# Graph attention on one core: three of a group's twelve gathers wait for the landing of an earlier one, and a group of gathers begins on target scores

**Profiler page.** How to read it: one execution, slowest core, us unless ns; L and a number is a source line. 1 busy time by engine, 2 the same in 40 slices (tenths; PEclk the granted TensorE clock), 3 DMA queues, 4 the chain that set the end, 5 groups by cost and what they waited for, 6 DMA issues and landing times.

```text
span 1114.2 us, 14947 instructions
## 1 busy us (share of the span) xinstructions
PE 949.9 (85%) x5195; PEld 820.9 (74%) x5195; DVE 788.3 (71%) x1394; ACT 508.3 (46%) x1016; POOL 378.1 (34%) x408
## 2 busy tenths in 40 slices
PE   0997879888889888778555589999999999999996
PEld 0776667767777777667444378899887989898996
DVE  6787678888988888888988846585555555555553
ACT  1200143444344344354331256656645666666663
POOL 0044777776767667676666000000000000000000
PEclk9997998999999989999877679999999999999999
DMA  7332444444344444344375000000000000000012
GB/s 220 105 109 73 135 138 132 128 138 134 112 128 131 119 115 133 106 129 125 112 230 154 30 29 1 1 1 1 29 1 29 1 29 1 29 1 1 1 39 78
DMA packets 51371, 89.34 MB, mean 80 GB/s; under 512 B 10454, under 2 KB 34346, under 8 KB 51277
## 3 DMA queue, kind: packets, MB, share of 16 engines
q0 software_dynamic: 18768, 52.88, 17.2%
q1 hardware_dynamic: 32509, 35.27, 10.0%
HBM read 81.42 MB, written 6.68 MB: 79 GB/s over the span
## 4 chain that ended last, share of the span: by engine, by line
PE 45%; DVE 35%; issue 8%; ACT 7%; POOL 2%; DMA 1%; DVEq 1%; ACTq 0%; SPq 0%; POOLq 0%
PE bank L888 12%; PE bank L890 12%; PE bank L889 12%; DVE G L1218 8%; DVE U L1326 8%; ACT junk L506 4%; PE bank L698 2%; DVE sums L1224 2%; PE bank L727 2%; DVE oh L1206 2%; POOL G L444 2%; DVE bank L1327 2%; DVE U L1323 2%; DVE ksum L1322 1%; PE bank L955 1%
## 5 line engine op out<-in xcount | busy, mean ns | idle before, releaser
L444 POOL DMA_INDIRECT G<-projected_rows,src_l x391 | 374.7, 958 | 228.5 <-issue 114.8
L1489 DVE TENSOR_TENSOR hil<-hid,hil 128x1024 fp32r<-128x1024 f32 (+2 forms) x112 | 122.0, 1089 | 202.3 <-ACT hil L639 202.2
L631 ACT ACTIVATE hid<-bank,faff 128x512 f32<-128x512 f32 (+2 forms) x224 | 158.9, 723 | 152.1 <-PE bank L890 150.1
L768 PE MATMUL bank<-G,oh 128*128 128x264 f32 x782 | 194.7, 409 | 38.3 <-DVE G L1218 37.3
L768 PEld LDWEIGHTS bank<-G,oh 128*128 128x128 f32 x782 | 155.7, 202 | 73.1 <-DVE G L1218 45.2
L888 PE MATMUL bank<-ew,hil 128*128 128x256 f32 (+1 forms) x400 | 113.6, 284 | 1.5 <-DVE feat_rows L1501 1.5
L889 PE MATMUL bank<-ew,hil 128*128 128x256 f32 (+1 forms) x400 | 113.2, 283 | 0.0
L890 PE MATMUL bank<-ew,hil 128*128 128x256 f32 (+1 forms) x400 | 113.0, 283 | 0.0
L639 ACT CAST hil<-hid 128x1024 fp32r<-128x1024 f32 (+2 forms) x112 | 105.3, 940 | 9.8 <-ACT hid L631 0.4
L1218 DVE TENSOR_TENSOR G<-G,bank 128x3072 f32<-128x3072 f32 (+1 forms) x33 | 109.1, 3306 | 0.0
L888 PE MATMUL bank<-frh,ew 128*128 128x512 f32 (+2 forms) x224 | 85.7, 383 | 9.9 <-DVE frl L1465 9.9
(11 more groups left out here) (292 smaller groups left out, 1640.6 us busy)
## 6 DMA issues: line engine op xcount, KB each, us to landing
dstb<-targets SPq DMA_DIRECT2D x32, 384.0 KB, 3.7
G<-projected_rows,src_l POOLq DMA_INDIRECT x391, 2.8
projected_rows<-sums SPq DMA_DIRECT2D x25, 132.0 KB, 2.7
x_in<-in_x SPq DMA_DIRECT2D x3, 1024.0 KB, 8.4
U<-in_x SPq DMA_DIRECT2D x24, 128.0 KB, 3.8
out<-feat_rows SPq DMA_DIRECT2D x24, 128.0 KB
TT<-in_W SPq DMA_DIRECT2D x8, 256.0 KB, 2.9
wqkv<-in_W SPq DMA_DIRECT2D x8, 256.0 KB, 3.0
```

The costliest lines, as they stand in the source:

```text
L444: g.indirect_dma_start(out=G[slot][:, c, :], out_offset=None, in_=table[:, :], in_offset=bass.IndirectOffsetOnAxis(ap=src_l[:, grp, c:c + ...
L631: A.activation(hid[layer][:, m, 0:cols], bank[2 * layer + m][:, 0:cols], ACT.Relu, bias=faff[:, 2 * layer + 1, j:j + 1], scale=faff[:, 2 * ...
L768: ins = T.matmul(b_seg[g % 2][:, 0:ROW], oh[g % 2][:, c, :], G[g % SLOTS][:, c, :], start=(c == 0), stop=(c == ch - 1))
L1489: V.tensor_tensor(hidl[layer][par][:, :, 0:cols], hid[layer][:, :, 0:cols], hidh[layer][par][:, :, 0:cols].bitcast(F32), ALU.subtract).the ...
```

**Timings so far.**

| | before |
|---|---|
| median of 3 runs | 1117.91 us |
| the profiled execution's own time | 1116.09 us |
| its span | 1114.2 us |
| TensorE busy | 949.9 us (85%) |
| VectorE busy | 788.3 us (71%) |
| ScalarE busy | 508.3 us (46%) |
| GpSimd busy | 378.1 us (34%), of it 374.7 us in 391 gathers of 958 ns |
| gather, from issue to landing | 2.8 us (median) |
| busy time in 200 to 300 us | TensorE 84.05, VectorE 86.35, ScalarE 42.27, GpSimd 72.88 us |

**Task.**

```python
h_prime = (x @ W + b).reshape(n, K, F_OUT)          # K = 8 heads of 32
h_src = jnp.sum(h_prime * a_src, axis=2)
h_trg = jnp.sum(h_prime * a_trg, axis=2)
e = leaky_relu(h_src[src] + h_trg[trg], 0.2)
exp_e = jnp.exp(e - jnp.max(e))
denom = segment_sum(exp_e, trg)
alpha = exp_e / (denom[trg] + 1e-10)
out = segment_sum(h_prime[src] * alpha[:, :, None], trg)
...   # mixing block over nodes, layer norm, router, eight experts
```

**Patch.** Each slot gets two landing semaphores in place of one: gathers of even number count on the first, those of odd number on the second, and `scores` waits for both. Before the first, fifth and ninth gather of a group GpSimd waits on the even semaphore until the gather two back has landed (for the first one that is the eleventh of the group in front). A group's start now waits for the target scores of the group in front in place of the sums of three groups back; the wait before the sixth gather is gone.

```diff
+WAYS = 2
...
-        gath = [sem(f"gath{i}") for i in range(SLOTS)]
+        gath = [[sem(f"gath{i}_{j}") for j in range(WAYS)] for i in range(SLOTS)]
...
+        def landed(grp, way):
+
+            return 16 * sum(len(range(way, CHUNKS[i], WAYS)) for i in range(grp % SLOTS, grp + 1, SLOTS))
...
-                need(pool, s["seg_ready"], grp - LEAD)
+                need(pool, s["hte_ready"], grp)
                 for c in range(CHUNKS[grp]):
-                    if c == 5:
-                        need(pool, s["hte_ready"], grp - LEAD + 2)
                     if c == 9 and 0 <= t < NT:
                         pool.wait_ge(s["u_mm"], 3 * t + 3)
+                    if c == 0 and grp:
+                        pool.wait_ge(gath[(grp - 1) % SLOTS][0], landed(grp - 1, 0))
+                    elif c in (4, 8):
+                        pool.wait_ge(gath[slot][0], landed(grp - SLOTS, 0) + 16 * (c // 2))
                     g.indirect_dma_start(
                         out=G[slot][:, c, :], out_offset=None, in_=table[:, :],
                         in_offset=bass.IndirectOffsetOnAxis(ap=src_l[:, grp, c:c + 1], axis=0),
-                    ).then_inc(gath[slot], 16)
+                    ).then_inc(gath[slot][c % WAYS], 16)
...
-                dve.wait_ge(gath[g % SLOTS], sum(16 * CHUNKS[i] for i in range(g % SLOTS, g + 1, SLOTS)))
+                for way in range(WAYS):
+                    dve.wait_ge(gath[g % SLOTS][way], landed(g, way))
```

**Estimate beforehand.** VectorE was taken as the bound at 16.28 us a group, with GpSimd becoming it by a little; 2.75 us for groups 2 and 3 plus 6 us for the next sixteen or so, about 9 us, gave 1126 us, range 1116.5 to 1140.

**Effect.** Slower: a run takes 6.2% more time than it did.

| | before | after |
|---|---|---|
| median | 1117.8 us (8 runs, 1115.81 to 1119.77) | 1188.09 us (8 runs, 1183.09 to 1190.28) |
| ratio | | 1.0625, 95% interval 1.0606 to 1.0645 |
| span of the profiled execution | 1114.2 us | 1187.2 us |

What follows compares the result with a forecast made beforehand.

Steps and rivals of the forecast that it cites:

- only about 1.3 us to spare: GpSimd's twelve gathers take 15.0 us a group against VectorE's 16.28 us, leaving 1.28 us that the change spends.
- the price of a wait: At each of a group's three landing waits, a gather starts 3.05 us after the awaited one, not 2.50: 0.55 us.
- 0.37 us in each of some sixteen groups: After groups 2 and 3, GpSimd's group of 16.65 us exceeds VectorE's by 0.37 us, adding 6 us.
- gathers that land late beside the broadcast: Side case: gathers landing late beside the broadcast of targets could cost over 20 us; no separate chance given.
- In later groups VectorE itself sets the pace: After the next sixteen or so groups VectorE has more to do and sets the pace; no loss added there.
- For groups 2 and 3: These groups already hold VectorE up, with two and three waits: 5 x 0.55 = 2.75 us added.
- the later start on target scores: A group's later start, on target scores, lies under the slack that VectorE's pace leaves; given nothing.
- pacing the gathers: No duration is inflated by gathers in flight, so pacing them was expected to give nothing back.

**Why the prediction was wrong.**

The main cause of the 70 us is the three landing waits: they make GpSimd's group 18.3 us long, above the 16.3 us that VectorE needs, and VectorE then waits for every group's last gather. With the waits taken out, and the rest of the change left in, the kernel took 1118.54 us, the time of before. The direction and this mechanism were forecast; the size was not: 1126 us (its terms add up to 1126.7), with 1140 us as the upper bound, against 1188.09 us.

- That GpSimd's 15.0 us has only about 1.3 us to spare under VectorE's 16.3 us held. With the wait before the fifth gather dropped, GpSimd's group was 16.9 us and the time 1143.53 us: up to group 22, while VectorE's pace was 16.3 us, it lost 0.56 us a group.
- The step that failed is the price of a wait, 0.55 us for each of the three. It came from one landing of 2.83 us and one case in which GpSimd woke 0.23 us after VectorE, ahead of a gather that carried that wait itself. It is right for the ninth gather (0.55 us). The first costs 1.04 us and the fifth 1.68 us, together 3.27 us a group where the prediction had 1.65 us. From group 3 to group 21 that made 36.5 us, 2.0 us a group, where the prediction had 0.37 us in each of some sixteen groups, 6 us.
- The first costs more because the group's other waits stand before the same gather, and its landing wait ends up in a separate wait instruction ahead of it: from the landing to the gather's start pass 0.74 to 0.77 us, 0.70 of them after that instruction's end, where the ninth, which carries its wait itself, starts 0.26 us after the landing. With the landing wait moved to the second gather, which has no other, it cost 0.55 us. The Trainium skill, Perfetto Trace Analysis, section Identifying Dependency Chains, says that an instruction waiting on several engines may get separate wait instructions in front of it. This case's trace agrees: the changed kernel shows 32 of them, one ahead of each group's first gather but the very first.
- The fifth costs more because the gather that it waits for lands in 3.3 to 5.1 us in place of 2.8 us (groups 3 to 28). With the broadcast of targets cut from 384 KB to 32 KB the wait fell to 1.14 us and the time to 1170.9 us; with the wait moved two gathers on it fell to 0.63 us and the time to 1160.02 us. The prediction named this danger ("gathers that land late beside the broadcast") and gave it over 20 us, but as a side case. It missed that the change brings it about: once VectorE waits for the landing, the broadcast that `scores` sets off meets the same two gathers in nearly every group. What delays the third gather beyond the broadcast's bytes stays open; with the small broadcast its latest landings (3.7 to 4.3 us) fell together with 16 KB packets of an instruction queue, which no run tested by itself.
- "In later groups VectorE itself sets the pace" failed with the same term. VectorE's groups last 17.03 us there. That covers a GpSimd group of 16.9 us (with two waits nothing was lost from group 22 to 28) but not one of 18.3 us: 7.6 us were lost between groups 21 and 28.
- The last groups were not in the sum at all. Before, the scores of group 31 came 43.1 us after those of group 28, because the gathers were ahead. Now each of these three groups takes 21 us, with waits of up to 4.74 us beside the loads of rows and weights: 19.7 us lost. With two waits the last groups still lost 14 us.
- For groups 2 and 3 the prediction had 2.75 us; they lost 7.9 us, with waits of 1.95 and 2.17 us before the ninth and fifth gather of group 2. Another 1.9 us were there ahead of group 2 and can't be put down to the waits, since profiles of kernels without effective waits are as far behind there.
- That the later start on target scores costs nothing was right: with it, and without the waits, the time was that of before. That pacing the gathers gives nothing back held in the durations: a gather is busy for 953 ns in place of 958 and lands in 2.8 us (median) as before, and VectorE's weighing of the rows takes 3305 ns in place of 3306.

**What to carry to other kernels.**

Price a wait by the landing of the very transfer that it waits for: a median of 2.8 us says little when another engine's transfers fall into step with the waits. Before putting waits on an engine, compare its period with that of the engine that sets the pace, in each stretch, the end included; a feeder (the engine that fetches for it) with 1.3 us to spare in 16.3 us can't pay 3.3 us. Late landings cost nothing while nobody waits and the feeder is ahead; a wait turns each of them into time.

**What the runs showed of the hardware.**

- A gather's busy time is not its landing: 0.95 us busy, 2.8 us to landing. The Trainium skill, Perfetto Trace Analysis, section DMA Instruction — SWDGE (GPSIMD), says that such an instruction's end in the profile is the end of writing descriptors and not of the data's movement; this trace agrees, VectorE starting 2.80 us after the start of a last gather that was busy for 0.94 us.
- A wait that is already met costs GpSimd nothing (gaps of 0.30 us with and without it). One that is not yet met lets the gather start 0.26 us after the landing, 3.05 us after the awaited one's start in the usual case. Where other waits stand before the same gather and the landing wait is in a separate instruction ahead of it, it is 0.77 us after the landing, 0.5 us later.
- Beside a 384 KB broadcast two gathers of 132 KB took 4.3 and 3.4 us to land in place of 2.8 us. With the broadcast cut to 32 KB the third gather of a group landed in 2.9 to 3.5 us in 20 of 26 groups, and in 3.7 to 4.3 us in the six in which a 16 KB packet of the instruction queue q8 began 1.1 to 2.0 us after its start.
